# One head per 32-row tile of the scores, with the query columns read in place

## The chip, the cores and the metric

The kernel runs on one core of a Trainium2 chip. The metric is the device time of one execution in microseconds (us). Three executions of the kernel before took 1481.05, 1485.82 and 1490.33 us, with a median of 1485.82 us.

## The reference

For each of 32 batches there are 56 token rows of width 256 (`x`) and 1500 context rows of width 256. Cut to what matters:

```python
x = x + tanh(g_xattn) * xattn(layernorm(x), context)   # 32 heads of width 8
x = x + tanh(g_ffn) * ffn(layernorm(x))                # a small causal attention, not touched here
# xattn:
q = x @ Wq.T ; k, v = interleaved columns of [context @ Wk.T, context @ Wv.T]
q, k = rmsnorm(q), rmsnorm(k)                          # over the 8 values of a head
out = softmax(q k^T / sqrt(8)) v                       # 56 x 1500 scores for each of 32 heads
```

Inputs and output are float32. The kernel keeps the normalised queries and keys as pairs of float16 numbers, a high part and a low part (the rest), and lets the products of all four combinations of parts add up.

## The kernel before, in words

The context rows of a batch are cut into 12 tiles of 125 rows, so the kernel goes through 384 tiles. The five engines and the sync queue (SP) each run their own list of instructions in one software pipeline over the tile number T, written out by hand; semaphores join them, and each engine and queue works in the order of its own list.

TensorE, in one step T (lines 1049 to 1065): it transposes the raw context tile T+7 into the PSUM bank XC (`context_transpose`, L944), projects tile T+5 to keys and values in the one bank Y with six matmuls of 512 columns (`project`, L1002), computes the scores of tile T into the four banks S (`score`, L1012), and multiplies the exponentials of tile T-1 with the values into the bank PV (`weigh`, L1026). Once per batch, at the tile number 1 of the next batch, it also brings the weighted sums back to token rows (`select`, L1041).

ScalarE in a step copies the values out of Y (L692), squares the keys (L695), takes the exponentials of the scores in two instructions of 896 elements per row (L708), casts the transposed context to its high part (L648) and gives a first estimate of the inverse root (L700, L702). Once per batch, ahead of the copy of the values, it copies PV out (`weighted_out`, L714).

VectorE in a step copies the keys of tile T+5 out of Y (`keys_out`, L830), which frees Y for the next projection, sums their squares (L834), normalises the keys of tile T+3 (L841), writes their high part (`keys_hi`, L851) and their low part (`keys_lo`, L856) as float16 into `kp`, and makes the low part of the context (L825). At tiles 2 to 5 of a batch one more instruction of the end of the batch before follows (L861, L866, L874, L880).

GpSimd refines the inverse root (L598 to L612) and, in eight of the twelve steps, builds one eighth of the next batch's block-diagonal queries (`build_q`, L592): two copies of 56 query columns, each multiplied by a mask that keeps one head of a pair.

SP, for each tile, waits for the low part, issues the DMA transpose of `kp` to `kt` (L557) and then the load of a later context tile (L549). `kp` has three buffers and `kt` five. The transpose of tile T+3 is issued in step T, and its result is wanted by the scores three steps on.

The scores of a tile: `kp` holds 16 pairs of heads, each 16 numbers high and 16 low, 512 columns in all. Transposed, they make 4 blocks of 128 rows, and each 32-row slice of a block is one pair of heads. A matmul of the scores uses 32 rows of the array: it loads the slice of `kt` as weights (32 x 128) and moves 112 columns of `q_bd` (two heads x 56). Each block is multiplied twice, with the high and with the low part of the queries, adding up in PSUM. That is 4 blocks x 2 parts x 4 slices = 32 matmuls a tile. The queries are prepared before the first tile (lines 790 to 817 on VectorE, L983 on TensorE, L666 on ScalarE).

Of the kernel before, what the change touches and what calls it, by code (L numbers as in the profile page):

```python
# [29 lines left out]
KG = H // 8  # L30
# [11 lines left out]
def gated_attention_kernel(nc, x, ctx_in, g_xattn, g_ffn, wq, wk, wv, w_gate, w_qkv, out):  # L42
    with ExitStack() as stack:
# [21 lines left out]
        mask2 = sb("mask2", [P, 2])  # L65
        mask_q = sb("mask_q", [P, 2, N], F16)
# [31 lines left out]
        q4 = sb("q4", [P, 2, 2, CT * H // 2, 2, 2 * DH], F16)  # L98
# [21 lines left out]
        kp = sb("kp", [P, KP_BUFS, H // 2, 2, 2 * DH], F16)  # L120
        kt = sb("kt", [P, KT_BUFS, KG, P], F16)
        q_bd = sb("q_bd", [P, 2, CHUNKS_K, 2, N], F16)
# [53 lines left out]
        sc_done, expa_done, expb_done, qbd_ready = map(sem, ("sc_done", "expa_done", "expb_done", "qbd_ready"))  # L176
# [347 lines left out]
        def _(sp):  # L524
# [28 lines left out]
            for T in range(NT):  # L553
                sp.wait_ge(lo_done, T + 1)
                if T >= KT_BUFS:
                    sp.wait_ge(sc_done, T - KT_BUFS + 1)
                sp.dma_start_transpose(kt[:, T % KT_BUFS], kp[:, T % KP_BUFS].rearrange("p g a r -> p (g a r)")  # L557
                                       ).then_inc(kt_ready[T % KT_BUFS], 16)
                if T + CX_BUFS + AHEAD_T - AHEAD_N < NT:
                    load(T + CX_BUFS + AHEAD_T - AHEAD_N)  # L560
# [4 lines left out]
        def _(pool):  # L565
# [23 lines left out]
            def build_q(n, c):  # L589

                src = q_t[:, c, n // 2:n // 2 + 1, HALF * (n % 2):HALF * (n % 2) + N]
                nc.gpsimd.tensor_tensor(q_bd[:, n % 2, c], src.broadcast_to((P, 2, N)), mask_q[:], ALU.mult  # L592
                                        ).then_inc(qbd_ready, 1)

# [21 lines left out]
            pool.wait_ge(q_done, 1)  # L616
            for c in range(CHUNKS_K):
                build_q(0, c)
            for T in range(-AHEAD_P, NT - AHEAD_P):
                keys_eps(T + AHEAD_P)  # L620
                if T >= 0 and 2 <= T % TILES < 2 + CHUNKS_K and T // TILES + 1 < B:
                    build_q(T // TILES + 1, T % TILES - 2)
# [5 lines left out]
        def _(act):  # L628
# [10 lines left out]
            for i in range(4):  # L639
                to = wq_t[:].rearrange("p c (g i f) -> p c g i f", g=KG, i=4)[:, :, :, i]  # L640
                of = S[:, 3].rearrange("p (c i g f) -> p c i g f", c=IC, i=4, g=KG)[:, :, i]
# [92 lines left out]
        def _(dve):  # L734
            for h in range(FH):
# [3 lines left out]
            nc.vector.tensor_reduce(mask2[:], ident[:].rearrange("p (q h d) -> p h q d", q=8, h=2), AX.XY,  # L739
                                    ALU.add).then_inc(s_dc, 1)  # L740
            nc.vector.tensor_reduce(mask8[:], ident[:].rearrange("p (h d) -> p h d", h=8), AX.X, ALU.add)
            nc.vector.tensor_copy(spread[:], ident[0:HALF, 0:N].rearrange("p (o k) -> p o k", o=1)
                                  .broadcast_to((HALF, 8, N)))
            dve.wait_ge(s_dc, 1)
            nc.vector.tensor_copy(mask_q[:], mask2[:].rearrange("p (h o) -> p h o", o=1).broadcast_to((P, 2, N))
                                  ).then_inc(s_const, 1)
# [22 lines left out]
            for part in range(2):  # L769
                if part:  # L770
                    dve.wait_ge(s_dc, 17)
                for w, bank in enumerate((XK, PV)):
                    for c in range(IC):
                        for r in range(2):
                            src = bank[:].rearrange("p (c r h d e) -> p c r e h d", c=IC, r=2, h=8, d=DH)[:, c, r]
                            at = w * 16 + r * 8
                            for e in range(2):
                                if e:
                                    hi, lo = (t[:, c, 1, at:at + 8].rearrange("p (j h) d -> p j h d", h=2)
                                              for t in (w_hi, w_lo))  # L780
                                else:
                                    hi, lo = (t[:, c, 0].rearrange("p (g i h) d -> p g i h d", g=KG, i=4)[:, :, 2 * w + r]
                                              for t in (w_hi, w_lo))
                                raw = src[:, e].rearrange("p (j h) d -> p j h d", h=2)
# [5 lines left out]
            def step(c, C):  # L790
# [8 lines left out]
                if is_chunk(c - 1):  # L799
# [11 lines left out]
                    hat = q.rearrange("p (g o h) d -> p g o (h d)", o=1, h=2)  # L811
                    high, low = (q4[:, (c - 1) % 2, part] for part in range(2))
                    nc.vector.tensor_copy(high, hat.broadcast_to((P, CT * H // 2, 2, 2 * DH))).then_inc(q_hi, 1)
# [277 lines left out]
```

## Time and profile before

| | |
|---|---|
| median of three runs | 1485.82 us |
| profiled execution | 1486.03 us |
| its span, first to last instruction | 1484.2 us |
| mean granted TensorE clock | 0.986 of full speed |
| instructions | 65540 |
| HBM read, written | 52.86 MB, 1.84 MB |
| DMA queue 1 | 265118 packets, 105.08 MB |

The profile is of one execution, and its times start at the first instruction. A TensorE matmul is recorded with its way through the array, so matmuls that follow each other overlap in the records, and four matmuls on different 32-row slices are under way at once. PEld are the weight loads, SPq is the sync queue as it issues DMAs. The tiles run from 97 us to about 1337 us of the span; ahead of them are the loads and the queries, behind them the second attention.

### The profile page before, as it was taken

Reading aid. Unit: us, or ns where it says so; the run is one execution under the profiler, and the core shown is the slowest. Engines: PE = TensorE matmul, PEld = TensorE weight load, DVE = VectorE, ACT = ScalarE, POOL = GpSimd, SP = SyncE. Lnnn points to the kernel's source line nnn. Section 1 sums busy time; section 2 is a strip of 40 time slices with the busy share of each in tenths; the row PEclk is TensorE's granted clock in tenths of the full one; section 3 lists DMA queues with packets and bytes.
Section 4 is the critical chain, followed back from the end, with each engine's and each line's share of the span. In section 5 each row is a group of like instructions: output and inputs, shape, how many; then the busy total and the mean of one; then the engine's idle time right before and its main releaser. Section 6 shows DMA issues by size and latency. Waiting matters only on the chain.

```text
span 1484.2 us, 65540 instructions
## 1 busy us (share of the span) xinstructions
PE 1424.1 (96%) x26474; PEld 1016.1 (68%) x26474; DVE 1075.4 (72%) x2878; ACT 1226.1 (83%) x2971; POOL 761.8 (51%) x2594
## 2 busy tenths in 40 slices
PE   4689999999999999999999999999999999988997
PEld 3457777777777777777777777777777777764664
DVE  6857777777777777777777777777777777756996
ACT  2759898998899998989989898998998898983553
POOL 1045555555555655555555555555565555531221
PEclk9979999999999999999999999999999999998999
DMA  5023444434434444444343433434434344330000
GB/s 121 5 57 82 83 85 84 82 83 83 82 84 81 84 82 83 83 83 84 81 84 82 84 84 83 84 84 84 82 85 82 83 84 83 84 49 1 17 17 19
DMA packets 265415, 109.26 MB, mean 74 GB/s; under 512 B 211723, under 2 KB 265115, under 8 KB 265118
## 3 DMA queue, kind: packets, MB, share of 16 engines
q1 hardware_dynamic: 265118, 105.08, 36.0%
q8 instruction: 213, 3.49, 1.0%
q14 instruction: 84, 0.69, 0.2%
HBM read 52.86 MB, written 1.84 MB: 37 GB/s over the span
## 4 chain that ended last, share of the span: by engine, by line
PE 94%; DVE 2%; ACT 2%; DMA 1%; SPq 1%; issue 0%; DVEq 0%; ACTq 0%
PE Y L1002 37%; PE PV L1026 23%; PE S L1012 13%; PE XC L944 9%; PE Y L449 2%; PE XK L1041 2%; PE S L473 2%; PE PV L491 1%; PE XK L445 1%; PE S L480 1%; PE S L970 1%; DMA wn_kv<-in_L_xattn_Wv_dram 1%; ACT prob L708 1%; PE S L470 1%; PE XK L441 0%
## 5 line engine op out<-in xcount | busy, mean ns | idle before, releaser
L708 ACT ACTIVATE prob<-S 125x896 f32<-125x896 f32 x768 | 666.9, 934 | 3.7 <-PE S L1012 3.7
L830 DVE COPY kc<-Y 128x256 f32<-128x256 f32 x384 | 162.9, 424 | 305.4 <-ACT ksq L695 305.4
L1026 PE MATMUL PV<-prob,v 125*27 125x168 f32 (+1 forms) x9216 | 371.7, 294 | 0.3 <-ACT prob L708 0.3
L1026 PEld LDWEIGHTS PV<-prob,v 125*27 125x27 f32 (+1 forms) x9216 | 246.4, 103 | 61.7 <-issue 0.8
L1002 PE MATMUL Y<-w_hi,cth 128*128 128x512 f32 x768 | 273.2, 437 | 4.5 <-DVE kc L830 4.5
L605 POOL TENSOR_TENSOR kmh<-kme,c_half 128x32 f32<-128x32 f32 x384 | 98.6, 257 | 343.9 <-ACT kr L702 343.9
L1012 PEld LDWEIGHTS S<-q_bd,kt 32*128 32x128 f16 x12288 | 159.5, 93 | 145.9 <-issue 145.9
L1002 PE MATMUL Y<-w_hi,ctl 128*128 128x512 f32 x768 | 243.2, 397 | 0.0
L1002 PE MATMUL Y<-w_lo,cth 128*128 128x512 f32 x768 | 242.2, 396 | 0.0
L692 ACT COPY v<-Y 128x256 f32<-128x256 f32 x384 | 143.1, 373 | 103.7 <-PE Y L1002 103.7
L1012 PE MATMUL S<-q_bd,kt 32*128 32x112 f16 x12288 | 220.1, 209 | 5.1 <-ACT prob L708 5.1
L598 POOL TENSOR_TENSOR kme<-kms,c_eps 128x32 f32<-128x32 f32 x384 | 139.9, 364 | 123.8 <-DVE kms L834 120.5
L856 DVE TENSOR_TENSOR kp<-khat,kp 128x256 f16<-128x256 f32 x384 | 182.7, 476 | 13.1
L825 DVE TENSOR_TENSOR ctl<-XC,cth 128x256 fp32r<-128x256 f32 x384 | 162.4, 423 | 18.9 <-ACT cth L648 17.5
L944 PE MATMUL XC<-ident,cx 128*128 128x128 f32 x768 | 169.4, 303 | 6.3 <-ACT q_t L666 4.9
L1002 PEld LDWEIGHTS Y<-w_hi,ctl 128*128 128x128 f32 x768 | 144.6, 188 | 35.3
L1002 PEld LDWEIGHTS Y<-w_lo,cth 128*128 128x128 f32 x768 | 145.0, 189 | 33.1
L648 ACT CAST cth<-XC 128x256 fp32r<-128x256 f32 x384 | 154.6, 402 | 14.8 <-PE XC L944 14.8
L841 DVE TENSOR_TENSOR khat<-kc,kr 128x256 f32<-128x256 f32 x384 | 159.5, 415 | 0.9 <-POOL kr L612 0.8
L834 DVE TENSOR_REDUCE kms<-ksq 128x32 f32<-128x256 f32 x384 | 157.0, 409 | 0.9
L695 ACT ACTIVATE ksq<-Y 128x256 f32<-128x256 f32 x384 | 150.5, 392 | 0.0
L592 POOL TENSOR_TENSOR q_bd<-q_t,mask_q 128x112 f16<-128x112 f16 x256 | 130.1, 509 | 33.5 <-ACT q_t L666 33.5
(147 smaller groups left out, 1652.9 us busy)
## 6 DMA issues: line engine op xcount, KB each, us to landing
cx<-in_ctx_dram SPq DMA_DIRECT2D x384, 125.0 KB
kt<-kp SPq DMA_TRANSPOSE x384, 3.1
xs<-in_x_dram SPq DMA_DIRECT2D x4, 448.0 KB
out_dram<-xs SPq DMA_DIRECT2D x32, 56.0 KB
wn_qkv<-in_L_ffn_W_qkv_dram SPq DMA_DIRECT2D x1, 768.0 KB, 11.7
xs<-in_x_dram SPq DMA_DIRECT2D x4, 64.0 KB
wn_q<-in_L_xattn_Wq_dram SPq DMA_DIRECT2D x1, 256.0 KB, 7.2
wn_kv<-in_L_xattn_Wk_dram SPq DMA_DIRECT2D x1, 256.0 KB, 8.6
```

The source lines that it names most:

```text
L648: nc.scalar.copy(cth[:, T % C_BUFS], x_ctx).then_inc(cth_ready, 1)
L695: nc.scalar.activation(ksq[:, T % 2], y_keys, ACT.Square, scale=DH ** -0.5).then_inc(sq_done, 1)
L708: nc.scalar.activation(dst, S[0:MT, 2 * half:2 * half + 2, 0:448], ACT.Exp, scale=DH ** -0.5).then_inc(done, 1)
L825: nc.vector.tensor_tensor(ctl[:, T % C_BUFS], x_ctx, cth[:, T % C_BUFS].bitcast(F32), ALU.subtract).then_inc(ctl_ready, 1)
L830: nc.vector.tensor_copy(kc[:, T % K_BUFS], Y[:, 0:256].rearrange("p (h d) -> p h d", d=DH)).then_inc(y_free, 1)
L834: nc.vector.tensor_reduce(kms[:, T % K_BUFS], ksq[:, T % 2], AX.X, ALU.add).then_inc(ms_done, 1)
L841: nc.vector.tensor_tensor(khat[:], kc[:, T % K_BUFS], kr[:, T % K_BUFS].rearrange("p (h o) -> p h o", o=1).broadcast_to((P, H, DH)), ALU.m ...
L856: nc.vector.tensor_tensor(parts[:, :, 1], hat, parts[:, :, 0], ALU.subtract).then_inc(lo_done, 1)
L944: tail = nc.tensor.transpose(x_ctx[:, c], cx[:, T % CX_BUFS, c * P:c * P + P], ident[:])
L1002: tail = nc.tensor.matmul(Y[:], a[:, T % C_BUFS, c], w[:, c].rearrange("p e h d -> p (e h d)"), start=(n == 0), stop=(n == len(steps) - 1))
L1012: tail = nc.tensor.matmul(S[:, i, g * 2 * N:(g + 1) * 2 * N], kt[rows, T % KT_BUFS, g], q_bd[rows, (T // TILES) % 2, part * KG + g] .rearr ...
L1026: tail = nc.tensor.matmul(PV[32 * quad:32 * quad + heads * VW, at * N:(at + heads) * N], v9[0:MT, T % VB, h * VW:(h + heads) * VW], prob[0 ...
```

## The change

Each 32-row slice holds one head instead of two. For a head the four groups of eight rows are: keys high, low, high, low. The queries' rows are: high, high, low, low. So one matmul over 32 rows gives all four products of parts, with no mask and no second pass. `keys_hi` and `keys_lo` write their half twice (512 elements instead of 256), `kp` has 1024 columns, and the DMA transpose gives 8 blocks instead of 4. The scores are 8 blocks x 4 slices = 32 matmuls that move 56 columns of `q_t` in place. `build_q`, `q_bd`, the masks and the semaphore between them are gone. The order of heads in the weights follows the new blocks.

```diff
-        q4 = sb("q4", [P, 2, 2, CT * H // 2, 2, 2 * DH], F16)
+        q4 = sb("q4", [P, 2, CT * H, 4, DH], F16)
-        kp = sb("kp", [P, KP_BUFS, H // 2, 2, 2 * DH], F16)
-        kt = sb("kt", [P, KT_BUFS, KG, P], F16)
-        q_bd = sb("q_bd", [P, 2, CHUNKS_K, 2, N], F16)
+        kp = sb("kp", [P, KP_BUFS, H, 4, DH], F16)
+        kt = sb("kt", [P, KT_BUFS, CHUNKS_K, P], F16)
...
-                sp.dma_start_transpose(kt[:, T % KT_BUFS], kp[:, T % KP_BUFS].rearrange("p g a r -> p (g a r)")
+                sp.dma_start_transpose(kt[:, T % KT_BUFS], kp[:, T % KP_BUFS].rearrange("p h a d -> p (h a d)")
...
-            def build_q(n, c):
-
-                src = q_t[:, c, n // 2:n // 2 + 1, HALF * (n % 2):HALF * (n % 2) + N]
-                nc.gpsimd.tensor_tensor(q_bd[:, n % 2, c], src.broadcast_to((P, 2, N)), mask_q[:], ALU.mult
-                                        ).then_inc(qbd_ready, 1)
...
-            pool.wait_ge(q_done, 1)
-            for c in range(CHUNKS_K):
-                build_q(0, c)
             for T in range(-AHEAD_P, NT - AHEAD_P):
                 keys_eps(T + AHEAD_P)
-                if T >= 0 and 2 <= T % TILES < 2 + CHUNKS_K and T // TILES + 1 < B:
-                    build_q(T // TILES + 1, T % TILES - 2)
...
-            nc.vector.tensor_reduce(mask2[:], ident[:].rearrange("p (q h d) -> p h q d", q=8, h=2), AX.XY,
-                                    ALU.add).then_inc(s_dc, 1)
...
-                    hat = q.rearrange("p (g o h) d -> p g o (h d)", o=1, h=2)
-                    high, low = (q4[:, (c - 1) % 2, part] for part in range(2))
-                    nc.vector.tensor_copy(high, hat.broadcast_to((P, CT * H // 2, 2, 2 * DH))).then_inc(q_hi, 1)
+                    hat = q.rearrange("p (h o) d -> p h o d", o=1)
+                    parts = q4[:, (c - 1) % 2]
+                    nc.vector.tensor_copy(parts[:, :, 0:2], hat.broadcast_to((P, CT * H, 2, DH))).then_inc(q_hi, 1)
                     dve.wait_ge(q_hi, C)
-                    nc.vector.tensor_tensor(low[:, :, 0:1], hat, high[:, :, 0:1], ALU.subtract).then_inc(q_lo1, 1)
+                    nc.vector.tensor_tensor(parts[:, :, 2:3], hat, parts[:, :, 0:1], ALU.subtract).then_inc(q_lo1, 1)
                     dve.wait_ge(q_lo1, C)
-                    nc.vector.tensor_copy(low[:, :, 1], low[:, :, 0]).then_inc(q_lo, 1)
+                    nc.vector.tensor_copy(parts[:, :, 3], parts[:, :, 2]).then_inc(q_lo, 1)
...
-            hat = khat[:].rearrange("p (g h) d -> p g (h d)", h=2)
+            hat = khat[:].rearrange("p (h o) d -> p h o d", o=1).broadcast_to((P, H, 2, DH))
...
-                nc.vector.tensor_copy(kp[:, T % KP_BUFS, :, 0], hat).then_inc(hi_done, 1)
+                nc.vector.tensor_copy(kp[:, T % KP_BUFS].rearrange("p h (b a) d -> p h b a d", a=2)[:, :, :, 0], hat
+                                      ).then_inc(hi_done, 1)
...
-                parts = kp[:, T % KP_BUFS]
+                parts = kp[:, T % KP_BUFS].rearrange("p h (b a) d -> p h b a d", a=2)
                 dve.wait_ge(hi_done, T + 1)
-                nc.vector.tensor_tensor(parts[:, :, 1], hat, parts[:, :, 0], ALU.subtract).then_inc(lo_done, 1)
+                nc.vector.tensor_tensor(parts[:, :, :, 1], hat, parts[:, :, :, 0], ALU.subtract).then_inc(lo_done, 1)
...
-                for g in range(KG):
-                    for part in range(2):
-                        for i in range(4):
-                            rows = slice(32 * i, 32 * i + 32)
-                            tail = nc.tensor.matmul(S[:, i, g * 2 * N:(g + 1) * 2 * N], kt[rows, T % KT_BUFS, g],
-                                                    q_bd[rows, (T // TILES) % 2, part * KG + g]
-                                                    .rearrange("p h n -> p (h n)"),
-                                                    start=(part == 0), stop=(part == 1))
+                n = T // TILES
+                for c in range(CHUNKS_K):
+                    for i in range(4):
+                        rows = slice(32 * i, 32 * i + 32)
+                        tail = nc.tensor.matmul(S[:, i, c * N:(c + 1) * N], kt[rows, T % KT_BUFS, c],
+                                                q_t[rows, c, n // 2, HALF * (n % 2):HALF * (n % 2) + N],
+                                                start=True, stop=True)
                 tail.then_inc(sc_done, 1)
...
-                    if T % TILES == 0:
-                        pe.wait_ge(qbd_ready, (T // TILES + 1) * CHUNKS_K)
```

## Rows read from the trace of the kernel before

**Rows 1.** The page: busy us, share and instructions by engine; the chain by engine.
```profile
PE 1424.1 (96%) x26474; PEld 1016.1 (68%) x26474; DVE 1075.4 (72%) x2878; ACT 1226.1 (83%) x2971; POOL 761.8 (51%) x2594
...
PE 94%; DVE 2%; ACT 2%; DMA 1%; SPq 1%; issue 0%; DVEq 0%; ACTq 0%
```

**Rows 2.** Windows: length, busy us of PE, PEld, DVE, ACT, POOL, granted clock, DMA share, GB/s.
```profile
300.00:700.00 400.00, 400.00 (x8038) 289.75 (x8037) 290.77 (x780) 361.12 (x875) 234.87 (x823) 1.00 0.41 83
700.00:1100.00 400.00, 400.00 (x8078) 289.77 (x8080) 289.12 (x775) 360.94 (x875) 234.85 (x825) 1.00 0.42 83
```

**Rows 3.** Timeline of one tile, TensorE: start us, us, what [idle before]; overlapping records merged.
```profile
703.37 0.57 PE L1012 MATMUL S<-q_bd,kt 32*128 32x112 f16 x32
...
704.96 0.71 PE L1002 MATMUL Y<-w_hi,cth 128*128 128x512 f32 x2
...
706.53 0.57 PE L1012 MATMUL S<-q_bd,kt 32*128 32x112 f16 x32
```

**Rows 4.** Timeline, stretches of 10 to 60 ns at the start of one tile's scores.
```profile
700.20 0.23 PE L1012 MATMUL S<-q_bd,kt 32*128 32x112 f16 x4
...
700.20 0.28 PE L1012 MATMUL S<-q_bd,kt 32*128 32x112 f16 x8
...
700.20 0.10 PEld L1012 LDWEIGHTS S<-q_bd,kt 32*128 32x128 f16 x4 [0.37 <-issue]
...
700.20 0.12 PEld L1012 LDWEIGHTS S<-q_bd,kt 32*128 32x128 f16 x8 [0.37 <-issue]
```

**Rows 5.** Timeline of TensorE in the last tiles, which project nothing any more.
```profile
1327.90 0.57 PE L1012 MATMUL S<-q_bd,kt 32*128 32x112 f16 x32 [1.02 <-ACT prob L708]
```

**Rows 6.** Timeline of the same tile as rows 3, ScalarE and VectorE.
```profile
703.47 0.37 ACT L692 COPY v<-Y 128x256 f32<-128x256 f32 x1 [0.24 <-PE Y L1002]
...
704.16 0.42 DVE L830 COPY kc<-Y 128x256 f32<-128x256 f32 x1 [0.86 <-ACT ksq L695]
```

**Rows 7.** Groups by form, VectorE 0 to 111 us: busy us, mean ns, idle before.
```profile
L813 DVE CAST q<-q_sb 128x1024 f16<-128x1024 f32 x8 | 5.5, 694 | 0.3
L815 DVE TENSOR_TENSOR q<-q_sb,q 128x512 f16<-128x512 f32 x8 | 5.5, 693 | 0.3
```

**Rows 8.** Groups by form, 300 to 1200 us.
```profile
L856 DVE TENSOR_TENSOR kp<-khat,kp 128x256 f16<-128x256 f32 x278 | 132.8, 478 | 9.5
...
L592 POOL TENSOR_TENSOR q_bd<-q_t,mask_q 128x112 f16<-128x112 f16 x186 | 95.0, 511 | 0.0
...
L851 DVE CAST kp<-khat 128x256 f16<-128x256 f32 x278 | 81.6, 294 | 9.4
...
L866 DVE SCALAR_TENSOR_TENSOR att<-XK,tg,rden 56x256 f32<-56x256 f32 x23 | 11.0, 479 | 0.4
```

**Rows 9.** The tile kp, 300 to 1200 us: duration ns min/median/max.
```profile
L856 DVE TENSOR_TENSOR kp<-khat,kp x278: 425/502/507, 300.4 to 1199.2; 128x256 f16<-128x256 f32 x139
```

**Rows 10.** Timeline of TensorE ahead of the first scores: two projections that follow each other.
```profile
92.83 0.71 PE L1002 MATMUL Y<-w_hi,cth 128*128 128x512 f32 x2 [0.74 <-DVE kc L830]
...
95.76 0.70 PE L1002 MATMUL Y<-w_hi,cth 128*128 128x512 f32 x2 [0.75 <-DVE kc L830]
```

**Rows 11.** Timeline of the step that ends a batch.
```profile
449.56 0.51 ACT L714 COPY pvs<-PV 128x448 f32<-128x448 f32 x1
...
450.29 1.01 PE L1041 MATMUL XK<-ident,pvs 128*56 128x36 f32 x16
```

**Rows 12.** Timeline of the same tile as rows 3, low part and sync queue.
```profile
702.44 0.50 DVE L856 TENSOR_TENSOR kp<-khat,kp 128x256 f16<-128x256 f32 x1
...
702.97 1.19 SPq L557 DMA_TRANSPOSE kt<-kp  x1
...
704.22 0.47 SPq L549 DMA_DIRECT2D cx<-in_ctx_dram  x1
```

**Rows 13.** The line L557 over the whole span: duration ns and landing us, min/median/max.
```profile
L557 SPq DMA_TRANSPOSE kt<-kp x384: 1188/1190/2604, 91.2 to 1328.9; - x192
...
DMA to landing us min/median/max: 2.4/3.1/5.0
```

More of the change, by code:

```diff
@@ L29 @@
 CHUNKS_K = H // 4
-KG = H // 8
 KT_BUFS, KP_BUFS, K_BUFS, C_BUFS = 5, 3, 3, 3
@@ L64, in gated_attention_kernel @@
         ident16 = sb("ident16", [P, P], F16)
-        mask2 = sb("mask2", [P, 2])
-        mask_q = sb("mask_q", [P, 2, N], F16)
         mask8 = sb("mask8", [P, 8])
@@ L175, in gated_attention_kernel @@
         y_free = sem("y_free")
-        sc_done, expa_done, expb_done, qbd_ready = map(sem, ("sc_done", "expa_done", "expb_done", "qbd_ready"))
+        sc_done, expa_done, expb_done = map(sem, ("sc_done", "expa_done", "expb_done"))
         pv_done, pvs_ready, sel_done, den_done, x1_done = map(sem, (
@@ L639, in _ @@
             for i in range(4):
-                to = wq_t[:].rearrange("p c (g i f) -> p c g i f", g=KG, i=4)[:, :, :, i]
-                of = S[:, 3].rearrange("p (c i g f) -> p c i g f", c=IC, i=4, g=KG)[:, :, i]
+                to = wq_t[:].rearrange("p c (g i f) -> p c g i f", g=CHUNKS_K, i=4)[:, :, :, i]
+                of = S[:, 3].rearrange("p (c i g f) -> p c i g f", c=IC, i=4, g=CHUNKS_K)[:, :, i]
                 tail = nc.scalar.copy(to, of)
@@ L738, in _ @@
             nc.vector.tensor_copy(ident16[:], ident[:])
-            nc.vector.tensor_reduce(mask2[:], ident[:].rearrange("p (q h d) -> p h q d", q=8, h=2), AX.XY,
-                                    ALU.add).then_inc(s_dc, 1)
             nc.vector.tensor_reduce(mask8[:], ident[:].rearrange("p (h d) -> p h d", h=8), AX.X, ALU.add)
             nc.vector.tensor_copy(spread[:], ident[0:HALF, 0:N].rearrange("p (o k) -> p o k", o=1)
[L743 to L746, printed above, removed]
+                                  .broadcast_to((HALF, 8, N))).then_inc(s_const, 1)
             def token_stats(part):
@@ L770, in _ @@
                 if part:
-                    dve.wait_ge(s_dc, 17)
+                    dve.wait_ge(s_dc, 16)
                 for w, bank in enumerate((XK, PV)):
@@ L778, in _ @@
                                 if e:
-                                    hi, lo = (t[:, c, 1, at:at + 8].rearrange("p (j h) d -> p j h d", h=2)
+                                    hi, lo = (t[:, c, 1, at:at + 8] for t in (w_hi, w_lo))
+                                else:
+                                    hi, lo = (t[:, c, 0].rearrange("p (g i) d -> p g i d", i=4)[:, :, 2 * w + r]
                                               for t in (w_hi, w_lo))
[L781 to L784, printed above, removed]
+                                raw = src[:, e]
                                 if part == 0:
@@ L981, in step @@
                         for g in range(G):
-                            at = (u * KG + g % KG) * 4
+                            at = (u * G + g) * 4
                             tail = nc.tensor.transpose(part_banks(c - 1)[u][:].bitcast(F16)[:, g * P:g * P + P],
-                                                       q4[:, (c - 1) % 2, g // KG, at:at + 4]
-                                                       .rearrange("p b a r -> p (b a r)"),
+                                                       q4[:, (c - 1) % 2, at:at + 4].rearrange("p h a d -> p (h a d)"),
                                                        ident16[:])
```

## The prediction

> **What bounds the kernel now.** I read the page's shares first. TensorE is busy 96% of the span and carries 94% of the chain, but its records overlap, and ScalarE stands at 83% [rows 1]. So I ask what one tile costs and how close the others are. The windows show a steady state: TensorE is never idle, at a granted clock of 1.00 (the 2.4 GHz level), ScalarE is busy 90% of the time, VectorE 72%, and the DMA engines 41 to 42% [rows 2]. One tile takes 706.53 - 703.37 = 3.16 us [rows 3]. The reader should see there that TensorE goes from scores to scores without waiting for anybody, while the two engines behind it do wait: ScalarE 0.24 us for the projection before it copies the values, VectorE 0.86 us for the squares before it frees Y [rows 6]. TensorE sets the pace, but by little: 0.24 us is all that ScalarE has left.
>
> A second limit hides under it. Ahead of the first scores TensorE does wait, for the copy of the keys, and projections follow each other every 95.76 - 92.83 = 2.93 us [rows 10]. That is the ring through the one bank Y: project, copy values, square, copy keys, project. No tile can take less than 2.93 us, whatever the scores cost.
>
> **The scores.** There are 32 loads and 32 matmuls before and after; only the moving columns halve. Four matmuls run side by side, so what counts is the spacing of the groups of four: 0.57 us for eight groups, 0.23 us for the first alone [rows 3, 4], so (0.57 - 0.23) / 7 = 0.049 us. 112 columns at 2.4 GHz are 0.047 us: the stream sets the spacing, with 2 ns on top. Taking half the stream, a group goes to 0.026 us, and eight groups save 8 x 0.0233 = 0.187 us a tile. The bounds are 0 (something else paces the groups as soon as the stream is shorter) and 8 x 0.0245 = 0.196 us (all of the spacing halves). Two things could pace them. One is the weight loads: four are recorded in 0.10 us and eight, two for each slice, in 0.12 us [rows 4], so a load for a slice already loading comes about 0.02 us after the first, and the loads of the four slices overlap. That fits into 0.026 us. The other is handing out instructions: 64 of them in the last tiles, where TensorE had just waited 1.02 us for the exponentials, still took the same 0.57 us [rows 5], so one each 0.34 / 56 = 6 ns or faster; the new pace needs 26 / 8 = 3.2 ns, which the eight loads in 0.02 us reach. I take 0.187 because both rows leave room for it.
>
> The Trainium skill (TensorE: Matmul & The Clock Gate, LDWEIGHTS) speaks against this change: a load takes its columns divided by 1.2 in ns, and a 32 x 128 load as much as a 128 x 128 one. That would be 107 ns here, no group could be faster than that, and halving the columns would give nothing. The trace disagrees, since groups already come every 49 ns. [...]
>
> The last tiles, where the exponentials and not the projections pace the pipeline, gain the same, since each set of exponentials waits for the whole set of scores [rows 5]. So 384 x 0.187 = 71.8 us as gross gain, and a tile of 2.98 us, 0.05 above the ring of Y.
>
> **VectorE.** The high part goes from 256 to 512 elements. 256 take 294 ns [rows 8] and a cast with a repeated source in the queries 694 ns for 1024 [rows 7], so 0.52 ns per element and 427 ns for 512: +0.13 us. The bounds are the 294 ns it has now and 694 ns (the fast form is lost with the new strides). The low part goes from 478 ns [rows 8] to 693, the row with exactly that form [rows 7]: +0.22. Its 425 to 507 ns [rows 9] rise with GpSimd's work beside it, and the 511 ns of `build_q` in eight of twelve steps go [rows 8]. In all +0.35 us a tile. That comes out of VectorE's 0.86 us of idle time, as does the 0.187 of the shorter tile, which leaves 0.32 us. So nothing in an ordinary tile. In the four steps that end a batch, one instruction of up to 479 ns more [rows 8] overdraws this by up to 0.16 us, and the ring of Y has only 0.05 us to give. I estimate 0.15 us a batch (bounds 0 and four times 0.16), 31 times, 5 us.
>
> **ScalarE.** Its work stays. Of its 0.24 us of idle time [rows 6] 0.05 is left. At the end of a batch the copy of PV ends at 449.56 + 0.51 = 450.07, and `select` starts at 450.29 [rows 11]. This slack of 0.22 shrinks by 0.187 for the shorter scores and 0.187 for the shorter tile: a new wait of 0.15 to 0.2 us, 31 times, 6 us. Behind `select` the weighing is queued, which nobody else waits for.
>
> **SP and the DMA engines.** The transpose doubles from 512 to 1024 columns, in issue (1.19 us) and in transfer. Issue is between 1.19 and 2.38; with the load's 0.47 [rows 12] SP is busy at most 2.85 of 2.98 us. If all the DMA share doubled it would be 0.83 x 3.16 / 2.98 = 0.88, still below one. The latency matters more: landing takes 3.1 us from the issue [rows 13], and I bound it by 3.1 and 6.2; I take 5.0, the issue doubled and 0.7 more for the data. From the copy of the values (700.30, one tile ahead of 703.47) to the end of the low part (702.94) are 2.64 us [rows 6, 12]; with 0.35 more and 0.03 until SP issues, 3.02. Then 5.0, together 8.0 us, against three tiles of 2.98 = 8.94. It holds with 0.9 us to spare. The writers of `kp` wait for the landing three tiles back, which has as much.
>
> **Ahead of the tiles.** The query parts are as long as before [rows 7]. The removed mask and the first eight `build_q` stand beside loads and query chunks that last longer. I count nothing, with 3 us either way.
>
> **Sum.** 1486.0 (profiled; the median is 1485.8) - 71.8 + 5 + 6 = 1425 us.
>
> **The rivals.**
> - *The transposes come late.* If landing doubles to 6.2 us, the path is 3.02 + 6.2 = 9.22 us over three tiles, 3.07 each: the gain is 0.09 x 384 = 35 us, 1451 us. For it: issue and data both double. Against it: part of the 3.1 us is completion, which doesn't. The matmuls of the scores would wait for DMA.
> - *The groups don't come faster*, because loads or instructions pace them. `select` shows that loads can: its matmuls move 36 columns each and still 16 take 1.01 us, over 0.05 us apiece [rows 11]. Halfway the time is about 1455 us, in full 1486, as the additions on VectorE stay covered in tiles of 3.16 us.
> - *VectorE loses the fast cast.* 694 instead of 427 ns leaves 0.05 us of idle time in an ordinary tile, and each of the end steps overdraws by 0.3 to 0.4: about 1 us a batch, 1445 us.
> - *SP becomes the bound, slower than before.* Some transposes take up to 2.60 us to issue instead of 1.19 [rows 13]: SP then stands still for over 1 us, as if room for descriptors had to be waited for. If 1024 columns make that the rule, one issue is 2 x 1.19 + 1.0 = 3.4 us, with load and gaps 3.9 us a tile: 1486 + 384 x 0.74 = 1770 us. It decides from an issue of 2.6 us on, where SP fills 3.16 us. Against it: the median is 1.190, hardly off the minimum.
> - *A floor under short matmuls*: if each of the 32 needs its own slot, at the 0.05 us and more of `select` [rows 11], the scores take 1.6 us instead of 0.39 and the time is about 1486 + 384 x 1.2 = 1950 us. The Trainium skill (TensorEngine Tiling (Array Packing), Instruction Overhead) says that each matmul has about 60 cycles of overhead, one of 60 columns costing as much as one of 1. Rows 4 speak against a floor that isn't shared by the slices.
>
> **Chances.** Forecast 0.60; late transposes 0.10; groups no faster 0.12 (half of it in full); VectorE 0.06; SP 0.09; the floor 0.03. The range takes in the forecast's bounds (1486 - 75 - 3 = 1408 at the low end) and reaches to the partial cases, up to 1462. A measurement of this kernel tells about 1% (15 us) from no change. Faster by more than that: 0.60 + 0.10 + 0.06 + 0.06 = 0.82; within 1%: 0.06; slower: 0.12.
>
> **What would show it.** The scores' 32 matmuls take about 0.39 us instead of 0.57, with groups of four 26 ns apart. A tile is 2.98 us. ScalarE's wait ahead of the values shrinks from 0.24 to about 0.05, VectorE's before Y from 0.86 to 0.3. The casts take 427 and 693 ns. `select` waits for ScalarE. TensorE waits for no transpose. I am wrong if the groups stay at 49 ns, if SP's transpose is issued in over 2.6 us, or if the first load of the scores waits for DMA.

## The result and the profile after

The changed kernel took 1426.97 us (median of four runs, 1419.48 to 1427.38) beside 1484.45 us before. The ratio is 0.960, with a 95% interval of 0.955 to 0.964. Run again beside other kernels it took 1427.39 us, ratio 0.964 (0.963 to 0.966). The forecast was 1425. The profiled execution took 1426.68 us, with a span of 1424.9.

The page of the kernel after, busy time by engine and the chain by engine, answers to [rows 1]:

```profile
PE 1354.5 (95%) x26474; PEld 959.3 (67%) x26474; DVE 1196.9 (84%) x2876; ACT 1227.7 (86%) x2971; POOL 657.4 (46%) x2338
...
PE 78%; ACT 9%; DMA 6%; DVE 5%; issue 1%; SPq 1%; DVEq 0%; ACTq 0%
```

TensorE still carries the chain, but 16% of it went to others, DMA among them. The same two windows as [rows 2]:

```profile
300.00:700.00 400.00, 396.99 (x8391) 285.12 (x8384) 342.42 (x809) 377.34 (x911) 209.22 (x772) 1.00 0.81 129
700.00:1100.00 400.00, 396.37 (x8414) 284.42 (x8413) 343.77 (x811) 377.20 (x913) 209.16 (x774) 1.00 0.82 129
```

TensorE now idles 3 to 4 us in 400. ScalarE is at 94%, VectorE at 86%, and the DMA share has doubled from 0.41 to 0.81. The timeline of TensorE, around one end of a batch (as [rows 3] and [rows 11]):

```profile
687.28 0.39 PE L991 MATMUL S<-q_t,kt 32*128 32x56 f16 x32
...
690.26 0.39 PE L991 MATMUL S<-q_t,kt 32*128 32x56 f16 x32
690.78 1.01 PE L1019 MATMUL XK<-ident,pvs 128*56 128x36 f32 x16
```

The scores' 32 matmuls take 0.39 us instead of 0.57, and a tile takes 690.26 - 687.28 = 2.98 us. Narrow stretches at the start of one tile's scores, as [rows 4]:

```profile
703.51 0.20 PE L991 MATMUL S<-q_t,kt 32*128 32x56 f16 x4
...
703.51 0.26 PE L991 MATMUL S<-q_t,kt 32*128 32x56 f16 x12
```

From there to the end are five more groups in 0.39 - 0.26 = 0.13 us: 26 ns a group, where it was 49. ScalarE and VectorE beside it, as [rows 6]:

```profile
687.10 0.23 ACT L687 ACTIVATE kr<-kln 128x32 f32<-128x32 f32 x1
687.38 0.37 ACT L677 COPY v<-Y 128x256 f32<-128x256 f32 x1
...
690.21 0.51 ACT L699 COPY pvs<-PV 128x448 f32<-128x448 f32 x1
...
688.08 0.42 DVE L809 COPY kc<-Y 128x256 f32<-128x256 f32 x1 [0.37 <-ACT ksq L680]
```

ScalarE's wait of 0.24 us is down to 0.05 (687.10 + 0.23 = 687.33 to 687.38; the view marks only longer ones), and VectorE's is 0.37 instead of 0.86. The copy of PV ends at 690.72, and `select` starts at 690.78, right behind it. The waits of 300 to 1140 us (us in total, times, longest):

```profile
DVE kc L809 <- ACT ksq L680: 96.8, 195, 1.3
...
ACT v L677 <- PE Y L981: 21.2, 51, 0.6
PEld S L991 <- DMA kt<-kp: 10.9, 15, 1.3
PEld XK L1019 <- ACT pvs L699: 5.5, 22, 0.3
PE S L991 <- DMA kt<-kp: 4.4, 8, 0.9
```

Two waits are new: `select` for the copy of PV, at the end of every batch, and the scores for a transpose, in some 20 tiles. The groups of VectorE by form in the same stretch, as [rows 8]:

```profile
L836 DVE TENSOR_TENSOR kp<-khat,kp 128x512 f16<-128x512 f32 x270 | 187.0, 692 | 9.3
...
L830 DVE CAST kp<-khat 128x512 f16<-128x512 f32 x270 | 115.3, 427 | 9.2
```

And the transpose over the whole span, as [rows 13]:

```profile
L553 SPq DMA_TRANSPOSE kt<-kp x384: 1230/1232/2974, 86.5 to 1273.4; - x192
...
DMA to landing us min/median/max: 3.0/3.7/7.6
```

Twice the columns cost SP 1.232 us instead of 1.190, and land 0.6 us later in the median, but up to 7.6 us after the issue instead of 5.0.

**Where the 59 us of the span went**, worked out from the starts of the scores in the two traces. From the first scores to the last it was 1238.0 us and is 1186.7: 51.3 less. 384 x 0.187 would be 71.8. Of the missing 20.5, 6.4 are at `select` (its step went from 4.107 to 4.127 us instead of to 3.92, 31 times), and 12 are steps of over 2.98 us elsewhere. Most of these are the steps after tiles 4 and 5 of a batch, 93 and 119 ns too long on average (6.6 us in all); the others, 5.8 us, are nearly all steps at single tiles that waited for a transpose. Some 2 us are not assigned. The first scores start 5.1 us earlier (97.3 to 92.2), and the part behind the start of the last scores is 2.9 us shorter (148.9 to 146.0). In the trace of a second execution of the changed kernel the tiles took 1185.8 us, so a difference of 1 us between two traces says nothing.

### The profile page after: what moved, and what is told of

It is laid out like the page before. It is cut to its first block, busy times and chain, and to the rows that moved or that the text cites. A ratio compares the mean times of both kernels' runs of the same rounds, so it can differ in the third digit from the quotient of the medians.

```text
span 1424.9 us, 65250 instructions
## 1 busy us (share of the span) xinstructions
PE 1354.5 (95%) x26474; PEld 959.3 (67%) x26474; DVE 1196.9 (84%) x2876; ACT 1227.7 (86%) x2971; POOL 657.4 (46%) x2338
## 4 chain that ended last, share of the span: by engine, by line
PE 78%; ACT 9%; DMA 6%; DVE 5%; issue 1%; SPq 1%; DVEq 0%; ACTq 0%
PE Y L981 31%; PE PV L1004 19%; PE XC L924 8%; PE S L991 6%; DMA kt<-kp 5%; ACT prob L693 4%; PE XK L1019 2%; PE Y L445 2%; PE S L469 2%; ACT v L677 1%; PE PV L487 1%; PE XK L441 1%; PE S L476 1%; ACT ksq L680 1%; DVE kp L836 1%
## 5 line engine op out<-in xcount | busy, mean ns | idle before, releaser
L836 DVE TENSOR_TENSOR kp<-khat,kp 128x512 f16<-128x512 f32 x384 | 265.9, 693 | 13.2
L991 PEld LDWEIGHTS S<-q_t,kt 32*128 32x128 f16 x12288 | 105.7, 91 | 152.2 <-issue 136.9
L588 POOL TENSOR_TENSOR kme<-kms,c_eps 128x32 f32<-128x32 f32 x384 | 149.1, 388 | 111.6 <-DVE kms L813 109.1
L830 DVE CAST kp<-khat 128x512 f16<-128x512 f32 x384 | 164.0, 427 | 13.1
L820 DVE TENSOR_TENSOR khat<-kc,kr 128x256 f32<-128x256 f32 x384 | 166.8, 434 | 0.3
L991 PE MATMUL S<-q_t,kt 32*128 32x56 f16 x12288 | 148.7, 184 | 10.5 <-DMA kt<-kp 5.6
```

The source lines that it names most:

```text
L820: nc.vector.tensor_tensor(khat[:], kc[:, T % K_BUFS], kr[:, T % K_BUFS].rearrange("p (h o) -> p h o", o=1).broadcast_to((P, H, DH)), ALU.m ...
L830: nc.vector.tensor_copy(kp[:, T % KP_BUFS].rearrange("p h (b a) d -> p h b a d", a=2)[:, :, :, 0], hat).then_inc(hi_done, 1)
L836: nc.vector.tensor_tensor(parts[:, :, :, 1], hat, parts[:, :, :, 0], ALU.subtract).then_inc(lo_done, 1)
L991: tail = nc.tensor.matmul(S[:, i, c * N:(c + 1) * N], kt[rows, T % KT_BUFS, c], q_t[rows, c, n // 2, HALF * (n % 2):HALF * (n % 2) + N], s ...
```

## The experiments

### The moved columns alone, with the rest of the change kept

```diff
-                        tail = nc.tensor.matmul(S[:, i, c * N:(c + 1) * N], kt[rows, T % KT_BUFS, c],
-                                                q_t[rows, c, n // 2, HALF * (n % 2):HALF * (n % 2) + N],
+                        tail = nc.tensor.matmul(S[:, i, c * N:(c + 2) * N], kt[rows, T % KT_BUFS, c],
+                                                q_t[rows, c, n // 2, 0:2 * N],
```

> The changed kernel, but each of the 32 score matmuls moves 112 columns instead of 56 (the second 56 land where the next block overwrites them; for odd batches the first 56 are not that batch's). The doubled writes on VectorE and the doubled transpose stay. Theory (the moved columns alone set the pace, the rest is covered): groups of four are 49 ns apart again, a tile is 3.17 us again, VectorE's longer work is covered, and select waits for nothing: 1426.7 + 384 x 0.187 = 1498, less 12 us for the waits at the ends of batches and a few us for late transposes, so 1480 to 1487 us. Rival (the halved columns were not what helped; it was the removed query building on GpSimd and the lost accumulation): stays near 1427 us. Rival (DMA and VectorE cost something by themselves): above 1490 us.

It took 1486.84 us, ratio 1.002 (0.999 to 1.004). Groups come every 49 ns again and a tile takes 3.167 us. The timeline of this kernel:

```profile
600.25 0.57 PE L991 MATMUL S<-q_t,kt 32*128 32x112 f16 x32
...
601.12 0.42 DVE L809 COPY kc<-Y 128x256 f32<-128x256 f32 x1 [0.64 <-ACT ksq L680]
```

VectorE still waits 0.64 us: its longer work is covered in a tile of 3.17 us. The tiles took 1240.0 us, beside 1238.0 in the kernel before. The whole gain hangs on the halved stream; against what the rest of the change costs in such tiles, taking away GpSimd's query building and the accumulation gave nothing that can be measured.

### The gain without the price

The kernel before, with 56 of its 112 columns moved:

```diff
-                            tail = nc.tensor.matmul(S[:, i, g * 2 * N:(g + 1) * 2 * N], kt[rows, T % KT_BUFS, g],
-                                                    q_bd[rows, (T // TILES) % 2, part * KG + g]
-                                                    .rearrange("p h n -> p (h n)"),
-                                                    start=(part == 0), stop=(part == 1))
+                            tail = nc.tensor.matmul(S[:, i, (g * 2 + part) * N:(g * 2 + part + 1) * N], kt[rows, T % KT_BUFS, g],
+                                                    q_bd[rows, (T // TILES) % 2, part * KG + g, 0],
+                                                    start=True, stop=True)
```

> The kernel before, but each score matmul moves 56 of the 112 columns and nothing accumulates, so half of the products are left out. Transposes stay at 512 columns and VectorE at 256 elements. This is the gain on TensorE without the price. Theory: a tile of 2.98 us; the price of the change was about 9 us at the ends of batches on VectorE and 5 us of late transposes, both absent here, while the wait of select for the copy of PV (0.2 us a batch) stays: 1484 - 72 + 6 = 1418 us, with a shorter half-clock stretch ahead of the tiles perhaps 1413. Rival (the second limit, the ring through Y, or ScalarE took most of the rest): 1427 us as the changed kernel.

It took 1417.16 us, ratio 0.955 (0.950 to 0.959). The timeline of this kernel:

```profile
601.51 0.39 PE L1012 MATMUL S<-q_bd,kt 32*128 32x56 f16 x32
...
604.49 0.39 PE L1012 MATMUL S<-q_bd,kt 32*128 32x56 f16 x32
```

The tiles took 1174.3 us, 12.4 less than in the changed kernel. Until the projections end, every step but `select`'s is 2.98 us, and `select`'s is 4.127 as in the changed kernel; the trace has no wait for a transpose. So the doubled transposes and the doubled writes together cost 12 us more than the query building did, which this kernel still does on GpSimd, and `select`'s wait comes from the faster scores alone.

### VectorE's part of the price

The changed kernel, with each half of the keys written once; the repeats are zeros, so the products with the low part of the queries are missing:

```diff
+            nc.gpsimd.memset(kp[:], 0.0)
...
-                nc.vector.tensor_copy(kp[:, T % KP_BUFS].rearrange("p h (b a) d -> p h b a d", a=2)[:, :, :, 0], hat
+                nc.vector.tensor_copy(kp[:, T % KP_BUFS, :, 0], khat[:]
...
-                nc.vector.tensor_tensor(parts[:, :, :, 1], hat, parts[:, :, :, 0], ALU.subtract).then_inc(lo_done, 1)
+                nc.vector.tensor_tensor(parts[:, :, 0, 1], khat[:], parts[:, :, 0, 0], ALU.subtract).then_inc(lo_done, 1)
```

> The changed kernel, but VectorE writes each half of the keys once (256 elements); the repeats in kp are zeros. Transpose and scores as in the changed kernel. Theory: the step after tile 5 of a batch goes from 3.17 to 2.98 us, and no other step changes: 31 x 0.19 + 16 x 0.18 = 9 us less, 1418 us. Late transposes stay, but the transpose is issued 0.35 us earlier, which takes most of the small ones away. Rival (VectorE's added time costs more than the ends of batches, by delaying Y's copy in every tile): a tile falls below 2.98 us and the gain is over 15 us.

1421.03 us, ratio 0.956 (0.952 to 0.960). The steps after tiles 4 and 5 are 2.98 and 3.00 us on average, and the tiles took 1180.9 us, 5.8 less. The expected 9 us were too many: the long steps of the changed kernel add up to 6.6. The waits of this kernel, 300 to 1140 us:

```profile
DVE kc L810 <- ACT ksq L681: 170.8, 260, 1.3
...
PEld S L992 <- DMA kt<-kp: 13.0, 20, 1.4
...
PE S L992 <- DMA kt<-kp: 4.5, 10, 1.0
```

VectorE now waits for ScalarE in 260 of some 270 tiles instead of 195. The waits for transposes stayed (22.7 us over the whole span, beside 20.9), though these were issued 0.4 us earlier: that part of the expectation was wrong. They are not near misses. The trace shows one thing more. Of the 384 transposes of the changed kernel 97 took over 1.6 us to issue; here, with as many columns, only 41 did. So neither the columns alone make the issues long, nor do the long issues make the waits.

### What paces the groups next

The changed kernel moving 28 columns:

```diff
-                        tail = nc.tensor.matmul(S[:, i, c * N:(c + 1) * N], kt[rows, T % KT_BUFS, c],
-                                                q_t[rows, c, n // 2, HALF * (n % 2):HALF * (n % 2) + N],
+                        tail = nc.tensor.matmul(S[:, i, c * N:c * N + N // 2], kt[rows, T % KT_BUFS, c],
+                                                q_t[rows, c, n // 2, HALF * (n % 2):HALF * (n % 2) + N // 2],
```

> The changed kernel with only 28 of the 56 query columns moved in each score matmul, so half of the scores are left out. It asks what paces the groups of four next, and how far the tile can fall. If the stream still paces: groups 14 ns apart (11.7 + 2.3), scores 0.094 us shorter, a tile would be 2.887 us, but the ring through Y holds it at 2.93: 384 x 0.05 = 19 us less than the changed kernel, less what the ends of batches take back, about 1412 us. If a load of 128 columns per slice or handing out instructions paces: groups stay at 20 to 26 ns, a tile 2.93 to 2.98 us, 1412 to 1427 us.

Its timeline:

```profile
502.09 0.37 PE L991 MATMUL S<-q_t,kt 32*128 32x28 f16 x32
...
505.06 0.37 PE L991 MATMUL S<-q_t,kt 32*128 32x28 f16 x32
```

Half the columns again, and the scores lost 0.02 us; in the trace's starts the groups are 25 ns apart instead of 26, and a tile takes 2.967 us. Ratio 0.957 (0.953 to 0.962), not to be told from the changed kernel. There is a floor of 25 ns under a group, 60 cycles at the granted 2.4 GHz, and the change lands on it. It is shared by the four slices. The Trainium skill has a rule of about 60 cycles for a matmul of up to 60 columns (TensorEngine Tiling (Array Packing), Instruction Overhead). In this trace the number fits a group of four side by side, not each matmul. Whether the loads or the matmuls make the floor was not tried, so it may be another floor of the same size.

### The end of a batch on VectorE, spread out

```diff
-                    if late == 3:
+                    if late == 4:
                         end_weighted(n)
-                    if late == 4:
+                    if late == 6:
                         end_add(n)
-                    if late == 5 and n % 2:
+                    if late == 8 and n % 2:
                         end_stats(n)
```

> The changed kernel with VectorE's work for the end of a batch put into steps 2, 4, 6 and 8 instead of 2, 3, 4 and 5. Theory (two or three long steps in a row overdraw VectorE's 0.3 us of idle time, which delays the copy that frees Y): the steps after tiles 4 and 5 fall from 3.17 to about 3.0 us, 5 to 9 us less, 1418 to 1422 us. Rival (those steps are long because the transposes of those tiles land late): no change, 1427 us.

1423.30 us, ratio 0.959 (0.957 to 0.961): not to be told from the changed kernel, and the tiles took 1185.0 us, 1.7 less, where 5 to 9 were expected. The long steps moved: those after tiles 4 and 5 became 7 and 100 ns too long on average, and that after tile 7 about 100 ns. The timeline of VectorE shows why:

```profile
698.85 0.42 DVE L809 COPY kc<-Y 128x256 f32<-128x256 f32 x1 [0.32 <-ACT ksq L680]
...
701.52 0.49 DVE L846 SCALAR_TENSOR_TENSOR att<-XK,tg,rden 56x256 f32<-56x256 f32 x1
702.05 0.42 DVE L809 COPY kc<-Y 128x256 f32<-128x256 f32 x1
...
704.98 0.42 DVE L809 COPY kc<-Y 128x256 f32<-128x256 f32 x1 [0.20 <-ACT ksq L680]
```

One instruction of 0.49 us alone makes 3.20 us from copy to copy (698.85 to 702.05). It overdraws the 0.3 us by itself, and the bank Y has next to no slack to swallow it: the next copy comes 2.93 us later (702.05 to 704.98), 0.05 less than a tile. No run of long steps is needed, so spreading them can't help much.

### The copy of PV ahead of the cast

```diff
-                if T > TILES and T % TILES == 1:
-                    weighted_out(T // TILES - 1)
...
                     exps(T, 1, expb_done)
+                if T > 0 and T % TILES == 0:
+                    weighted_out(T // TILES - 1)
```

> The changed kernel with ScalarE's copy of PV moved ahead, from the start of the next step to right behind the exponentials, ahead of the cast of the context. Theory (select waits 0.2 us for that copy in each batch since the change): the step of select falls from 4.13 to about 3.92 us, 31 x 0.2 = 6 us less, 1421 us. Rival (the 0.5 us then delay the cast of the context, its low part on VectorE and the estimate, and come back in the next step): no change or a few us more.

1421.55 us, ratio 0.958 (0.956 to 0.960), and the tiles took 1181.7 us, 5 less. The timeline of this kernel:

```profile
686.63 0.39 PE L991 MATMUL S<-q_t,kt 32*128 32x56 f16 x32
686.94 1.01 PE L1019 MATMUL XK<-ident,pvs 128*56 128x36 f32 x16
...
690.55 0.39 PE L991 MATMUL S<-q_t,kt 32*128 32x56 f16 x32
```

`select` follows the scores at once, and its step is 690.55 - 686.63 = 3.92 us, 0.207 less, as expected.

### One tile more for the transposes

```diff
-AHEAD_P, AHEAD_N, AHEAD_T = 5, 3, 7
+AHEAD_P, AHEAD_N, AHEAD_T = 6, 4, 7
```

> The changed kernel with the projection 6 and the normalised keys 4 tiles ahead of the scores instead of 5 and 3, so that a transpose has four tiles of time instead of three. Theory: the waits of TensorE for transposes (22 us in 32 waits in the changed kernel's profile, of which about 5 us lengthened the tiles) go, the rest stays: 1422 us. Rival (late transposes cost nothing net, the tiles after them catch up): 1427 us.

1423.71 us, ratio 0.960 (0.958 to 0.963): no change that can be told. The waits for transposes are gone from the trace, and the tiles took 1182.8 us, 4 less. But the first scores start at 95.3 us instead of 92.2. One more tile has to be prepared first, and 2.93 us for it would fit; it isn't shown, since kernels whose front is that of the changed kernel start anywhere from 91.3 to 97.5 us. In this one execution the one paid for the other.

### All three

> The changed kernel with all three: transposes one tile earlier, the end of the batch spread over steps 2, 4, 6 and 8, and the copy of PV right behind the exponentials. If the three losses are separate they add up: 5 + 8 + 6 = 19 us less, 1408 us, and every step but select's is 2.98 us. If they share a cause (VectorE's lag), less: 1415 us.

The three edits above together. 1421.08 us, ratio 0.957 (0.955 to 0.960): neither of the two expected figures, and not to be told from the copy of PV alone (0.958). The tiles took 1172.9 us, 14 less than in the changed kernel, and the first scores started at 96.3 us, 4 later. In the tiles the losses are separate but for VectorE's, which spreading doesn't mend; in the time of the kernel the other two don't add up to anything that can be told.

### The last addition of a batch on GpSimd

The changed kernel with the copy of PV ahead, as above, and

```diff
+            def pool_add(n, T):
+                rows = batch_rows(n % 2)
+                pool.wait_ge(me_done, T + 1)
+                pool.wait_ge(att_done, n + 1)
+                row = xs[rows, n // 2 + 1].rearrange("p (i l d) -> p l i d", i=4, l=HQ)
+                nc.gpsimd.tensor_tensor(row, row, att[rows].rearrange("p (l i) d -> p l i d", i=4), ALU.add
+                                        ).then_inc(x1_done, 1)
+                pool.wait_ge(x1_done, n + 1)
...
                 keys_eps(T + AHEAD_P)
+                if T > TILES and T % TILES == 4:
+                    pool_add(T // TILES - 1, T + AHEAD_P)
...
-                    if late == 4:
-                        end_add(n)
```

> The changed kernel with the copy of PV right behind the exponentials (that alone took 0.21 us from the step of select) and with the last addition of a batch (L854, 0.42 us) moved from VectorE to GpSimd. Theory (the steps after tiles 4 and 5 are long because VectorE has 0.35 to 0.49 us more to do in each of them than its 0.3 us of idle time): select's step 3.92 us, the steps after tiles 4 and 5 near 2.98 to 3.05, and 6 + 6 us less than the changed kernel, 1415 us; the pipeline is not longer ahead of the tiles. Rival (GpSimd's addition sits in its ring of small operations and delays the roots of the next tiles, or slows VectorE beside it): those steps stay at 3.1 us or more, 1421 us as with the copy of PV alone.

1421.89 us, ratio 0.960 (0.958 to 0.961), beside 0.964 (0.963 to 0.966) of the changed kernel in the same group, so 0.4 to 0.5% faster than it. In the tiles the copy of PV alone had given 5.0 us. GpSimd's addition, 300 to 1140 us:

```profile
L590 POOL TENSOR_TENSOR xs<-xs,att 56x256 f32<-56x256 f32 x22 | 18.9, 861 | 1.7
```

The step after tile 5 is 33 ns too long on average instead of 126. The step after tile 4, expected to mend as well, is still 79 ns too long, beside 102 in the changed kernel run again: the weighting (`att`, 0.48 us), which comes one step before the addition, stayed on VectorE. This fits the spread variant, where each of the two instructions took its long step with it. The tiles took 1180.9 us, only 1 less than with the copy of PV alone, since this execution had more waits for transposes (46, 27.7 us). The step after tile 5 is shown, and its worth stays open.

The changed kernel itself ran again in that group, unedited, with the ratio just given (median 1427.39 us):

> The changed kernel once more, beside the other runs of this group: 1420 to 1427 us, ratio 0.960.

### Why some transposes land late

```diff
-                sp.dma_start(cx[0:MT, T % CX_BUFS], rows[n, :, tile]).then_inc(ctx_loaded[T % CX_BUFS], 16)
+                part = MT if T < CX_BUFS else 16
+                sp.dma_start(cx[0:part, T % CX_BUFS], rows[n, 0:part, tile]).then_inc(ctx_loaded[T % CX_BUFS], 16)
```

> The changed kernel with 16 instead of 125 rows in every load of context rows after the sixth, so most of the context is stale and the results are not the reference's. It asks why some transposes take 2 to 3 us to issue and land late. Theory (the transposes' 1024 packets and the load's 125 stand in the same queue, and a transpose waits for room behind a load that is still under way): issues of over 1.6 us (97 of 384 in the changed kernel) go to nearly none, the latest landing falls from 7.6 to under 5 us, TensorE waits for no transpose, 5 us less. Rival (the transposes stand in each other's way, or the fetching of instructions does): 60 or more long issues remain and so do the waits.

1423.44 us, ratio 0.961 (0.960 to 0.962), against 0.964 beside it: 4 us less. The tile `kt` in this kernel's trace, idle time of TensorE before the scores by cause, and the landing:

```profile
L554 SPq DMA_TRANSPOSE kt<-kp x384: 1231/1232/2813, 88.6 to 1269.3; - x192
...
  DMA kt<-kp: 2.1, 4
...
DMA to landing us min/median/max: 3.0/3.2/5.4
```

The waits fell from 20.9 us (31 times) to 2.1 us (4 times) and the latest landing from 7.6 to 5.4 us. So late landings come from the load's data moving beside the transpose's. But the long issues stayed: 97 of 384 took over 1.6 us, exactly as many as before. My mechanism for them, room in the queue behind the load, is wrong, and their cause stays open. They are also not what TensorE waits for. In the changed kernel run again, 23 tiles waited for their transpose, and only one of these was itself a long issue; of 24 landings that took over 5.8 us, 23 followed an issue of the usual length. For 10 of the 23 tiles the transpose before was a long one, where one in four is, so it may play a part; that isn't shown.

### An issue that really doubles

```diff
-                sp.dma_start_transpose(kt[:, T % KT_BUFS], kp[:, T % KP_BUFS].rearrange("p h a d -> p (h a d)")
-                                       ).then_inc(kt_ready[T % KT_BUFS], 16)
+                for half in range(2):
+                    sp.dma_start_transpose(kt[:, T % KT_BUFS, 4 * half:4 * half + 4],
+                                           kp[:, T % KP_BUFS, 16 * half:16 * half + 16].rearrange("p h a d -> p (h a d)")
+                                           ).then_inc(kt_ready[T % KT_BUFS], 16)
```

> The changed kernel with the transpose of 1024 columns issued as two of 512. The forecast had counted with an issue that doubles with the columns; the changed kernel showed 1.23 instead of 1.19 us. Here the issue really takes 2 x 1.19 = 2.4 us, with the load 2.85 us of SP's time in a tile of 2.98. Theory (an issue has a fixed price, and this is what a doubled one would have done): landing 1.2 us later, so the path of three tiles has no slack left: waits of TensorE for transposes in a good part of the tiles, 1430 to 1450 us. Rival (the path has the 0.9 us to spare that the forecast gave it at a landing of 5.0 us): as the changed kernel, within 5 us.

1595.55 us, ratio 1.077 (1.075 to 1.079): slower than the kernel before, and far beyond both expectations. The sync queue in this kernel, and then its chain by engine:

```profile
700.56 2.89 SPq L554 DMA_TRANSPOSE kt<-kp  x2
703.50 0.48 SPq L545 DMA_DIRECT2D cx<-in_ctx_dram  x1
704.09 2.52 SPq L554 DMA_TRANSPOSE kt<-kp  x2
706.65 0.48 SPq L545 DMA_DIRECT2D cx<-in_ctx_dram  x1
707.24 2.84 SPq L554 DMA_TRANSPOSE kt<-kp  x2
```

```profile
PE 35%; SPq 26%; DMA 22%; DVE 9%; ACT 4%; issue 3%; DVEq 0%; ACTq 0%
```

Two issues take 2.5 us where neither is long, and 3.3 on average in the 161 of 384 tiles where one is; 2.82 us over all. With the load of 0.49 SP needs 3.3 us a tile on average, more than the 2.98 of a tile, and so falls behind; TensorE waited 370 us for transposes.

## Why the prediction was right, and where it was not

**The sum.** 1425 forecast and 1427 measured agree better than the terms do. For the tiles the forecast was 71.8 - 5 - 6 = 60.8 us less, and the traces show 51.3. The 5.1 us ahead of the tiles and the 2.9 behind them filled the gap in this pair of traces, and neither was forecast. Beside the second group of runs (1481.02 and 1427.39 us) the gain is 53.6 us.

**The scores.** Right in mechanism and size. The stream of the moved columns set the spacing of the groups. Forecast: 26 ns a group, 0.39 us, a tile of 2.98. Measured: 26 ns, 0.39, 2.98. The wide variant, at 1.002 of the time before, shows that nothing else in the change makes it faster. The floor was nearer than I saw: I argued that loads and instructions leave room for 26 ns, and the variant of 28 columns shows that they would not for 24. The row of `select`, which I took as a sign that loads can pace, didn't bear on this: its operands are float32, those of the scores float16, and no run separates its loads from its stream.

**`select`.** Right: forecast 0.15 to 0.2 us a batch, measured 0.207, and moving the copy took just that away. ScalarE's remaining wait of 0.05 us in an ordinary tile was right too.

**VectorE.** 427 and 693 ns are what the query rows gave. The idle time left in an ordinary tile was forecast as 0.32 us and reads 0.37. The loss at the ends of batches was forecast as 5 us and measured as 6.6 in the long steps, 5.8 in the tiles of the variant with single writes. The reason was loose: I spoke of four steps that overdraw together, but a single one is enough.

**SP and the transposes.** Here the forecast was right by two errors that met. The term "issue doubled" was wrong: 1.232 us instead of up to 2.38. The landing followed, 3.7 instead of 5.0 (5.0 was the issue doubled and 0.7 for the data; the data took 0.6). And the sentence "It holds with 0.9 us to spare" was wrong as well: with an issue that doubles the kernel takes 1595 us. What I called the rival "SP becomes the bound" and gave 0.09 needed no issue of 3.4 us; twice the existing issues were enough, 2.82 us on average, because SP's share of 2.85 in 2.98 us leaves no room for the issues that take a microsecond more. The rival "late transposes" did happen, in 31 waits and for about 6 us, by a tail of late landings and not by a doubled median. These waits, put at nothing in the sum, are what the tiles lost beyond the forecast, together with 1.6 us more at the ends of batches and the 2 us not assigned.

**Ahead of the tiles.** I counted nothing within 3 us and the profiled pair shows 5.1. The stretch in which the granted clock falls to 1.2 GHz differs from one execution to the next. The window of 60 to 110 us, first of the changed kernel, then of the variant with 28 columns, which has the same front:

```profile
60.00:110.00 50.00, 36.26 (x452) 25.46 (x452) 32.90 (x77) 32.94 (x81) 16.75 (x61) 0.90 0.40 71
```

```profile
60.00:110.00 50.00, 36.30 (x385) 25.52 (x385) 29.08 (x70) 28.50 (x71) 14.02 (x51) 0.76 0.29 56
```

At a granted clock of 0.90 the first scores start at 92.2 us, at 0.76 at 97.5; the kernel before had 0.80 and 97.3. The variant on the kernel before had 0.90 and started at 91.9. The clock is not all of it: the variants with single writes and with light loads had 0.90 too and started at 94.0 and 94.3. So the 5.1 us in this pair of profiles are no part of the change. The part behind the last scores also differs among the traces of variants that don't touch it, from 142.8 to 151.1 us. That the two offset the unforecast waits for transposes is luck.

**The rivals' prices.** Two of them were summed wrongly, which didn't enter the forecast. With "about 1 us a batch" in place of the 5 us, the lost fast cast would give 1425 - 5 + 31 = 1451 us, not 1445. With a floor under each matmul the scores would grow from 0.57 to 1.6 us, 1.03 and not 1.2 more, so 1486 + 384 x 1.03 = 1882 us, not 1950.

## What to carry to other kernels

Where small matmuls run side by side on slices of the array, count the spacing of the groups, not the durations of the records: here it followed the moved columns from 112 to 56 (49 to 26 ns) and hardly to 28 (25 ns). Before a DMA is made larger, ask what an issue costs and what its bytes cost: here the issue was nearly all fixed price. And a queue that is planned to 95% of a tile is full: here the long issues, one in five, took it over the tile.

## What the runs showed of the hardware that I had not expected

- A transpose by DMA of 128 x 1024 16-bit values is issued in 1.232 us, one of 128 x 512 in 1.190. The data took 0.6 us longer to land (3.7 instead of 3.1).
- Of 384 transposes of 512 columns 26 took over 1.6 us to issue (31 in the variant on the kernel before), of 1024 columns 97, and again 97 with an eighth of the load's rows. With 1024 columns and single writes on VectorE it was 41, so the columns alone don't make them long. Whether VectorE's longer writes do, or the later moment at which the transpose is then issued, is open.
- A group of four loads and four matmuls on four 32-row slices came every 49 ns with 112 moved columns, every 26 with 56 and every 25 with 28.
- The addition of 56 x 256 float32 that took VectorE 0.42 us took GpSimd 0.86.
